# A mixture-of-experts layer on one core: first shared group scaled by itself, four of eight routers in column strips

**Profiler page.** One profiled execution on the slowest core, in us unless ns is written; L12 is line 12 of the kernel. 1 busy time (PEld: TensorE's weight loads), 2 busy tenths in 40 slices (PEclk: granted clock), 3 DMA queues, 4 the chain that ended last, 5 costly groups with the idle time before them and its releaser, 6 DMA issues.

```text
span 586.1 us, 9625 instructions
## 1 busy us (share of the span) xinstructions
PE 568.5 (97%) x2594; PEld 280.3 (48%) x2594; DVE 412.4 (70%) x911; ACT 309.3 (53%) x595; POOL 172.5 (29%) x247
## 2 busy tenths in 40 slices
PE   5899999999999999999999999999999999999997
PEld 1224746556473444444434444444444465655646
DVE  2588788777887676667566666666664278797976
ACT  2667858243535676677676666666655221122220
POOL 0000000000344233323233322333200388776850
PEclk9999999999999999999999999999999999999999
DMA  8999949835638999999999999999993677989792
GB/s 284 401 385 377 334 144 323 286 109 181 229 83 186 245 264 252 262 260 263 228 251 247 259 210 232 247 233 261 237 203 100 231 235 232 369 314 349 239 328 82
DMA packets 176545, 145.86 MB, mean 249 GB/s; under 512 B 119728, under 2 KB 136112, under 8 KB 176496
## 3 DMA queue, kind: packets, MB, share of 16 engines
q1 hardware_dynamic: 165696, 109.85, 70.1%
q0 software_dynamic: 10800, 35.40, 20.3%
HBM read 89.24 MB, written 28.05 MB: 200 GB/s over the span
## 4 chain that ended last, share of the span: by engine, by line
PE 49%; DMA 14%; DVE 13%; SPq 9%; POOL 6%; ACT 5%; issue 4%; DVEq 0%; POOLq 0%; ACTq 0%
PE bank L1248 16%; PE bank L1182 14%; PE bank L1264 9%; PE bank L1197 6%; POOL wexp L575 5%; DMA htx<-in_xT 3%; SPq L448 3%; SPq L441 3%; PE bank L1161 2%; DMA wexp<-in_xT 2%; DVE wexp L806 2%; DMA htx<-in_w_up 2%; DMA htx<-gs_t 2%; DMA area<-in_w_up 1%; DVE gs_t L976 1%
## 5 line engine op out<-in xcount | busy, mean ns | idle before, releaser
L1264 PE MATMUL bank<-wexp,htx 128*128 x426 | 103.3, 379 | 2.9 <-issue 1.8
L1248 PE MATMUL bank<-wexp,xb 128*128 x432 | 99.0, 379 | 0.7 <-issue 0.7
L1248 PE MATMUL bank<-wexp,area 128*128 x420 | 96.4, 379 | 0.0
L1182 PE MATMUL bank<-xb,swgu 128*128 128x512 f16 x384 | 83.7, 379 | 0.4 <-DVE xb L853 0.4
L536 POOL COPY idx_e<-slot_tok 128x1 int32<-128x1 int32 x71 | 14.8, 209 | 235.1 <-DVE xb L988 119.4
L1182 PE MATMUL bank<-htx,swgu 128*128 128x512 f16 x384 | 83.7, 379 | 0.0
L540 POOL DMA_INDIRECT area<-in_x,idx_e x71 | 72.4, 1019 | 13.9 <-POOL idx_e L536 10.8
L575 POOL DMA_INDIRECT wexp<-slot_rows,idx_c x64 | 70.6, 1104 | 18.4 <-issue 11.6
L1264 PEld LDWEIGHTS bank<-wexp,htx 128*128 128x128 f16 x426 | 41.0, 98 | 55.1 <-issue 7.1
L1248 PEld LDWEIGHTS bank<-wexp,xb 128*128 128x128 f16 x432 | 41.7, 98 | 53.1 <-issue 4.0
L1248 PEld LDWEIGHTS bank<-wexp,area 128*128 128x128 f16 x420 | 40.8, 98 | 50.0 <-issue 1.5
(11 more groups left out here) (157 smaller groups left out, 687.4 us busy)
## 6 DMA issues: line engine op xcount, KB each, us to landing
slot_rows<-area SPq DMA_DIRECT2D x71, 256.0 KB, 3.6
htx<-in_xT SPq DMA_DIRECT2D x5, 1024.0 KB, 10.2
wexp<-in_w_gate SPq DMA_DIRECT2D x9, 512.0 KB, 8.8
wexp<-in_w_up SPq DMA_DIRECT2D x9, 512.0 KB, 9.6
area<-in_w_down SPq DMA_DIRECT2D x9, 512.0 KB, 5.8
wexp<-in_xT SPq DMA_DIRECT2D x4, 1024.0 KB, 13.9
acc<-in_xT SPq DMA_DIRECT2D x4, 1024.0 KB, 9.2
acc<-in_x SPq DMA_DIRECT2D x4, 1024.0 KB, 5.8
```

Of the source, the lines that this page charges most:

```text
L1182: last = mm(ps[b][:, :], swgu[:, which, wp, k, m * P:(m + 1) * P], xhl[:, xp, k, :], start=n == 0, stop=n == 3 * KH - 1)
L1248: last = mm(ps_gu[b][:, :], xts[b][:, xp * KH + k, :], w, start=n == 0, stop=n == 3 * KH - 1)
L1264: last = mm(ps_y[b][:, :], hts[:, b, hp * KM + m, :], w, start=n == 0, stop=n == 3 * KM - 1)
```

**Old kernel.**

| | before |
|---|---|
| median of 3 runs | 591.35 us (591.05 to 592.6) |
| the profiled execution's own time | 587.91 us |
| its span in the profile | 586.1 us |
| TensorE busy | 568.5 us (97%) |
| VectorE busy | 412.4 us (70%) |
| ScalarE busy | 309.3 us (53%) |
| GpSimd busy | 172.5 us (29%) |
| granted TensorE clock | 0.999 |
| DMA | 145.86 MB, 249 GB/s |

**Reference program.**

```python
logits = (x @ wt.T + repeat(g @ wg.T)) / 2
scores = softmax(logits)
topk_w, topk_idx = top_k(scores, 2);  topk_w /= topk_w.sum(-1) + 1e-20
y_all[e] = (leaky(x @ w_gate[e]) * (x @ w_up[e])) @ w_down[e]
y = sum over the 2 picked experts of topk_w * y_all
p = (leaky(x @ sw_gate) * (x @ sw_up)) @ sw_down
out = x + y + p
```

**Patch.** The first group of tokens gets a scale of its own, from its own squared sum, so its split and its first two gate-up steps don't wait for the other seven groups. Those two steps are placed among the routers: the first behind router 3 (in another order of passes, so that the halves of the weights are needed one after another), the second behind router 6. Routers 0 to 3 stay plain; in routers 4 to 7 the four parts of the contraction go to four column strips of 32 (weights padded to 32 columns) and land in four ranges of partitions, and one fp32 product with a selection matrix (0.5 in column e where the partition is e modulo 32) adds the parts, halves them and brings tokens to the partitions; it takes the place of the transposes in all eight groups. The bias is added later to the tokens' logits. In VectorE's order the evictions of logits stand in front of splits. The squared sums, the loads of x and of the weights that are only measured, the first and second choice, the ranks and counts move in the order; each group of x gets another home, and the loads to measure from expert 2 on wait for the routers.

```diff
-MEASURE_A = [[gu(1)], [gu(2)], [gu(3)], [gu(4)], [gu(6)], [gu(7)]] + [[]] * 10
-MEASURE_B = [[dn(1)], [dn(2)], [dn(3)], [dn(4)], [dn(6)], [dn(7)]] + [[]] * 10
-MEASURE_DOWN = [[gu(5), dn(5)], [], [], []]
+MEASURE_A = [[], [], [gu(2)], [dn(3)], [gu(6)], [gu(7)]] + [[]] * 10
+MEASURE_B = [[], [gu(0), dn(0), gu(1), dn(1)], [dn(2), gu(3)], [gu(4)], [dn(6)], [dn(7)]] + [[]] * 10
+MEASURE_DOWN = [[dn(4), gu(5), dn(5)], [], [], []]
...
         def x_router(g):
-            at = (g - 4) * KH * GT
-            return (flat(xa), xb[:, :], htx[:, 0:2048], htx[:, 2048:4096])[g] if g < 4 else wexp[:, at:at + KH * GT]
+            if g in (0, 6, 7):
+                return {0: flat(xa), 6: hot_t[:, E_SIZE:E_SIZE + KH * GT], 7: area2[:, :]}[g]
+            at = {1: E_SIZE, 2: 3 * E_SIZE // 2, 3: 0, 4: KH * GT, 5: 2 * KH * GT}[g]
+            return wexp[:, at:at + KH * GT]
+
+        def x_home(g):
+            v = x_router(g) if g < HOMES else flat(xa)
+            return v.rearrange("p (k t) -> p k t", k=KH)
+
+        def sh(s):
+            return 0 if s < KS else 1
...
             def load_to_measure(n):
+                if n == gu(2):
+                    sp.wait_ge(lt_mm, NG)
+                    sp.wait_ge(biasin_ok, 1)
+                    sp.wait_ge(bias_mm, 1)
+                    sp.wait_ge(xsq_act, NG // 2)
+                    sp.wait_ge(xsq_dve, NG // 2)
...
+                sp.dma_start(x_router(0)[:, k * GT:(k + 1) * GT], xT_v[:, k, 0:GT]).then_inc(x1_in[k], 16)
+            for g in range(1, NG):
+                if g == 2:
+                    load_chunk(SG)
+                if g == 4:
+                    load_chunk(SU)
+                sp.dma_start(x_router(g).rearrange("p (k t) -> p k t", k=KH), xT_v[:, :, g * GT:(g + 1) * GT]
+                             ).then_inc(xt_in[g], 16)
+                if g == 1:
+                    sp.dma_start(cst[:, :], consts).then_inc(cst_in, 16)
...
+            pool.wait_ge(xsq_dve, 1)
+            nc.gpsimd.partition_all_reduce(sq_all[:, X0:X0 + 1], x_squares[:, 0:1], P, bass.bass_isa.ReduceOp.add).then_inc(x0all_ok, 1)
...
+            square_x(1)
+            square(SG)
+            high(SG)
+            square_x(3)
+            square(SU)
+            high(SU)
+            square_x(5)
+            act.wait_ge(cst_in, 48)
+            A(tri[:, :], cst[:, C_TRI:C_TRI + P], C)
+            A(ones[:, :], cst[:, C_TRI:C_TRI + P], C, bias=1.0, scale=0.0).then_inc(cast, 1)
             for g in range(EARLY):
                 for m in range(KS):
                     s = g * KS + m
+                    if s == 2:
+                        act.wait_ge(exp_in, 1)
+                        A(prob, keep, ACT.Exp).then_inc(exp_ok, 1)
...
+            def first_scale():
+                dve.wait_ge(x0all_ok, 1)
+                power(sq_all[:, X0:X0 + 1], half_exp[:, X0:X0 + 1], scale[:, X0:X0 + 1], inv[:, X0:X0 + 1]).then_inc(x0scale_ok, 1)
+                dve.wait_ge(x0scale_ok, 1)
+
+            def first_high():
+                src = x_home(0)
+                for k in range(KH):
+                    V.tensor_scalar(xhl_early[:, 0, k, :], src[:, k, :], scale[:, X0:X0 + 1], None, ALU.mult).then_inc(xhi_ok, 1)
+
+            def first_low():
+                src = x_home(0)
+                for k in range(KH):
+                    dve.wait_ge(xhi_ok, k + 1)
+                    V.scalar_tensor_tensor(xhl_early[:, 1, k, :], src[:, k, :], scale[:, X0:X0 + 1], xhl_early[:, 0, k, :],
+                                           ALU.mult, ALU.subtract).then_inc(xlo_ok, 1)
...
+            def logits_out(g):
+                dve.wait_ge(lt_mm, g + 1)
+                if g >= 2:
+                    dve.wait_ge(log_tr, g - 1)
+                rows = NE if g < STRIPS_AT else P
+                V.tensor_copy(lt[0:rows, g % 2, :], ps_lt[g % 2][0:rows, :]).then_inc(lt_ok, 1)
...
+            def bias_out():
+                dve.wait_ge(bias_mm, 1)
+                V.tensor_scalar(bias_sb[:, :, :], ps_bias[:, 0:NG * NE].rearrange("p (g e) -> p g e", e=NE), 0.5, None,
+                                ALU.mult).then_inc(bias_ok, 1)
+                dve.wait_ge(bias_ok, 1)
...
+            def first_choice():
+                dve.wait_ge(log_tr, NG)
+                dve.wait_ge(xsq_act, NG // 2)
+                by_group = logit.rearrange("p (g t) e -> p g t e", g=NG)
+                then(V.tensor_tensor(by_group, ps_log[:, 0:NC * NE].rearrange("p (g t e) -> p g t e", g=NG, e=NE),
+                                     bias_sb[:, :, :].unsqueeze(2).to_broadcast([P, NG, TPG, NE]), ALU.add))
...
+            square_x(0)
+            first_scale()
+            logits_out(0)
+            first_high()
+            logits_out(1)
+            first_low()
+            chunk_scale(SG)
+            square_x(2)
+            logits_out(2)
+            chunk_low(SG)
+            chunk_scale(SU)
+            dve.wait_ge(scale_ok, 2)
+            V.tensor_scalar(inv_sh[:, 0, :], inv[:, SG:SU + 1], inv[:, X0:X0 + 1], None, ALU.mult).then_inc(sh0_ok, 1)
+            logits_out(3)
+            chunk_low(SU)
+            square_x(4)
+            bias_terms()
+            logits_out(4)
+            dve.wait_ge(sh0_ok, 1)
             for g in range(EARLY):
                 for m in range(KS):
                     s = g * KS + m
+                    if s == 1:
+                        logits_out(5)
+                        square_x(6)
+                        logits_out(6)
+                        bias_out()
+                        logits_out(7)
                     if s == 2:
-                        counts()
+                        first_choice()
...
                     shared_h(s, m, ht_early, LOW_A[s])
-                    if s == 0:
+                    if s == 2:
                         second_choice()
-                    if s == 1:
+                        x_scale()
...
-            def logits_tr(j):
-                pe.wait_ge(lt_ok, j + 1)
+            def router(g):
+                if g:
+                    pe.wait_ge(xt_in[g], 16)
+                if g >= 2:
+                    pe.wait_ge(lt_ok, g - 1)
+                for k in range(KH):
+                    if g == 0:
+                        pe.wait_ge(x1_in[k], 16)
+                    xk = x_router(g)[:, k * GT:(k + 1) * GT]
+                    if g < STRIPS_AT:
+                        last = mm(ps_lt[g % 2][0:NE, :], wt_sb[:, k, 0:NE], xk, start=k == 0, stop=k == KH - 1)
+                    else:
+                        last = mm(ps_lt[g % 2][k * COLS:(k + 1) * COLS, :], wt_sb[:, k, :], xk, start=True, stop=True,
+                                  tile_position=(0, k * COLS))
+                last.then_inc(lt_mm, 1)
+
+            def logits_tr(g):
+                if g == 0:
+                    pe.wait_ge(cst_in, 48)
+                pe.wait_ge(lt_ok, g + 1)
+                rows = NE if g < STRIPS_AT else P
                 for t in range(TPG):
-                    c = order[j] * TPG + t
-                    last = nc.tensor.transpose(ps_log[:, c * NE:(c + 1) * NE], lt[:, j % 2, t * P:(t + 1) * P],
-                                               ident[0:NE, 0:NE])
+                    c = g * TPG + t
+                    last = mm(ps_log[:, c * NE:(c + 1) * NE], lt[0:rows, g % 2, t * P:(t + 1) * P],
+                              cst[0:rows, C_SEL:C_SEL + NE], start=True, stop=True)
                 last.then_inc(log_tr, 1)
 
-            for j, g in enumerate(order):
-                if j:
-                    pe.wait_ge(xt_in[g], 16)
-                if j >= 2:
-                    pe.wait_ge(lt_ok, j - 1)
-                for k in range(KH):
-                    if j == 0:
-                        pe.wait_ge(x1_in[k], 16)
-                    last = mm(ps_lt[j % 2][0:NE, :], wt_sb[:, k, :], x_router(g)[:, k * GT:(k + 1) * GT],
-                              start=k == 0, stop=k == KH - 1)
-                last.then_inc(lt_mm, 1)
-                if j == 0:
-                    pe.wait_ge(cst_in, 48)
-                    mm(ps_bias[0:NE, 0:NG], wg_sb[:, :], cond_sb[:, :], start=True, stop=True).then_inc(bias_mm, 1)
-                if j >= 1:
-                    logits_tr(j - 1)
-            logits_tr(NG - 1)
+            def bias_sums():
+                pe.wait_ge(biasin_ok, 1)
+                mm(ps_bias[:, 0:NG * NE], cst[0:G, C_ONE:C_ONE + P], bias_in[:, :, :].rearrange("p g e -> p (g e)"),
+                   start=True, stop=True).then_inc(bias_mm, 1)
+
+            def first_gate_up():
+                halves = ((0, ps_g[0]), (1, ps_u[0]))
+                for which, ps in halves:
+                    pe.wait_ge(hi_ok, which + 1)
+                    for k in range(KH):
+                        if which == 0:
+                            pe.wait_ge(xlo_ok, k + 1)
+                        for xp in range(2):
```

(114 more changed lines are left out.)

67 lines of the change are left out of this document (22 added, 45 removed).

**Outcome.** Slower: a run takes 1.1% more time than it did.

| | before | after |
|---|---|---|
| median | 591.62 us (591.05 to 592.6, 4 runs) | 597.38 us (596.04 to 601.44, 4 runs) |
| ratio after/before | | 1.0107, 95% interval 1.0056 to 1.0159 |
| the profiled execution's own time | 587.91 us | 596.04 us |
| its span | 586.1 us | 594.2 us |
| its mean granted TensorE clock | 0.999 | 0.989 |

The kernel became slower by 1.1%.

The account below looks back on a forecast made before the run. TensorE was taken to bound the kernel from about 17 us on; 10.8 us removed by strips, 3 us added by logits, leaving 7.5 us, less waits, gave about 4.5 to 5 us: forecast 586.5 us, range 583.0 to 591.0.

Parts of the forecast that it names:

- the strips run side by side: Late routers, four strips each: each of four routers falls from 3.60 to about 0.9 us, 10.8 us removed in all.
- the logits product costs 0.8 us: Logits step as a real fp32 product: about 0.8 us where transposes took 0.41 us, 3 us more over eight groups.
- the third gate-up starts near 47 us: TensorE in front of the shared experts: the third gate-up should start near 47 us, where it starts at 52 us before.
- 2 to 3 us of new waits in front: First two gate-ups moved between routers need ScalarE's and VectorE's splits in order: 2 to 3 us of new waits, also at last evictions.
- the 7.5 us that it names: Gain left in front after 10.8 us removed by strips and 3 us added by the logits step, before any waits.
- the splits on VectorE may hold TensorE about 1 us: Behind the third gate-up: choices delay VectorE, so the next group's four splits (2.74 us) may hold TensorE about 1 us.
- Everything after stands in one row on TensorE, so what this stretch loses, the end loses: Behind the front stretch: TensorE work follows in one row, so time lost in front is lost at the end.
- The strongest way to the other side: Late routers: fp32 strips run one after another, nothing removed, logits cost 3 us, end near 594 us; chance of slower 0.09.

**Why the prediction was wrong.**

The forecast was 586.5 us, a gain of about 5 us; the changed kernel took 597.4 us. The main cause of the measured outcome: TensorE's clock falls to 1.2 GHz in stretches that the change left thin or idle, for which the forecast had no term at all. By the granted clock of each execution the changed kernel loses 7.5 us (median of 4) against 0.6 us before (median of 13, of other sessions). At full clock the two kernels take the same within the spread, 590.5 and 589.3 us. So the slowdown of about 6 us goes with the clock. The forecast gain of about 5 us failed for other reasons: in one execution of a variant (the second gate-up dealt out in pieces between the strips, and ScalarE's four measures, the squared sums of the first expert weights, moved ahead of it) the clock never fell before the tail. It started the third gate-up 5.8 us earlier than before, had 0.5 us of that left at the slot map (64 matmuls ahead of the fourth shared group, behind the routing tables) and ended 2.4 us later than before.

Point by point:

- That the strips run side by side, 10.8 us less: right. A strip router takes 1.06 us against 3.60, 10.2 us in four. The Trainium skill, "TensorE: Matmul & The Clock Gate", section "Why this matters for your kernels", has 2.38 times for three column groups. This trace agrees that they run together: it has 3.4 times for four strips, in fp32. With all eight routers plain the kernel took 604.1 us.
- That the logits product costs 0.8 us, 3 us more in all: mis-sized. It took 1.05 us against 0.41 of the transposes, 5.1 us more over eight groups. The price came from a product with small operands (0.20 us for two instructions), and here four products make eight instructions that load 128 columns of weights to stream 8.
- That the third gate-up starts near 47 us, against 52: right wherever the clock held. It started at 46.65 us with the second gate-up dealt out between the strips, and at 46.70 us in an execution with the changed kernel's own TensorE order. In the changed kernel's profiled execution it started at 51.47 us, and the 4.8 us between are 1.3 us of the router at 18.20 (4.90 against 3.60), 0.8 us of the strip router at 37.78, 0.8 us of the product behind it, 1.35 us of the gate-up, and small pieces.
- That there are 2 to 3 us of new waits in front: nothing of the kind. In front the changed kernel's TensorE waits only for x, 7.5 us, and before it waited 8.7 us in all. That the third gate-up comes near 47 us wherever the clock holds is thus in part luck: the products cost 2 us more than forecast and the waits 2 to 3 us less.
- The sum itself slipped. From the 7.5 us that it names, its own terms (2 to 3 us of waits in front and 1 us for VectorE) leave 3.5 to 4.5 us, not 4.5 to 5.
- What the sum left out is the clock: this is the step that failed first. It took a busy TensorE for a TensorE at full speed: all durations came from a kernel whose clock was full nearly to its end, and the change turned a dense row of routers into strips of 1 us and products of 8 columns. With the second gate-up dealt out in three pieces between them, and no other edit, the loss to the clock went from 7.5 to 3.6 us and the kernel from 597.4 to 593.7 us (ratio 1.0061 against 1.0107, each to its own runs of before; the intervals overlap). With plain routers the loss was 3.6 us too, at 604.1 us. And with only ScalarE's four measures moved ahead of the second gate-up, so in the changed kernel's own TensorE order, the clock held in front in the profiled execution, and the slot map came at 137.3 us instead of 142.6. Where there was a real wait a fall followed in some executions: 1.8 us for the third group of x, 0.9 and 0.9 us for VectorE, 2.6 to 2.8 us at the experts.
- That the splits on VectorE may hold TensorE about 1 us: the step that failed beside it, by its size. From the third gate-up to the slot map the changed kernel takes 91.2 us against 86.4, and TensorE's waits for VectorE in it sum to 5.2 us (0.89, 0.92, 0.86, 1.11 and 1.46) against 0.7. The choices of 8 us in all now follow the second gate-up, behind a wait of 2.8 us for the exponential that stands behind four measures on ScalarE, and 7.5 us of VectorE stay idle before, because the eighth router waits behind that gate-up. The forecast looked at the next group alone; the lateness went on to 140 us. That VectorE had little slack, and freed buffers and so started loads later, is read from single traces. With the pieces in place and the four measures shared out, the exponential's wait went to 0.5 us, but only 1.0 us came back between the third gate-up and the slot map, and the median at full clock did not move (589.5 against 589.6 us). No run gave VectorE's lateness back as a whole, so its price in the median is not shown.
- "Everything after stands in one row on TensorE, so what this stretch loses, the end loses": too simple for a gain. With the pieces, the third gate-up started 5.4 us earlier than before, the slot map 1.2 us earlier, and the end came 7.5 us later, 3.4 us of them by falls of the clock behind the slot map.
- The strongest way to the other side was named as strips that run one after another, 594 us. The kernel did come out slower, but not for that reason: the strips do run together.

Left open: behind the slot map the changed kernel loses 4.0 us more than before, 1.7 of them by the clock, and the profiled executions of its six variants lose 2.9 to 8.7 us. At the first experts TensorE waits 2.1 to 2.8 us for a transposed tile where it waited 0.96 us, though the order of the work is the same; in each of those traces the DMA queues move next to nothing for 1 us just there and an instruction load falls 1.5 to 2 us ahead of it, where the kernel before has none (none between 165 and 194 us), which may be the cause and was not tried. And one wait in the late groups for rows gathered by expert grew from 1.05 to 2.5 us. Which of the edits made the clock better in the best variant (the pieces, and the measures shared out over two places: 591.5 us, ratio 1.0019), the pieces or the shared measures, was not separated beyond the pieces alone: 3.6 us of loss against 1.8, on two chips.

**What to carry to other kernels.**

Making one TensorE operation three times faster can be paid back by the clock if what takes its place is thin: look at the granted clock of the new stretch, and try dealing dense matmuls out between thin ones (here the same 24 matmuls, moved, went with half the loss). When a stage in front of a loaded engine gets shorter, follow that engine's order through until its next real slack, not to the next wait, and ask what its idle time ahead is waiting for. Ask also whether the end still follows the stretch that got shorter: compare starts at several marks down to the end. Read every execution's mean clock beside its time: (1 - clock) x time told in one column what the medians, with a spread of 5 us, could not.

**What the runs showed of the hardware.**

- A fall to 1.2 GHz took away 1.7 us of full clock in these traces, the longest (37.9 to 44.8 us of the changed kernel) 3.4 us. Waits from 0.8 to 2.8 us stood before most of them, and before the longest none, only strips and 8-column products. Waits as long passed without a fall elsewhere (2.64 us at the experts, 0.88 and 0.92 us in the first group). The same order on TensorE had a fall at 38 us in one execution and none in front in another, whose only edit was on ScalarE.
- Four fp32 matmuls in four column strips take 1.06 us where four one after another take 3.60 us, eight instructions both times.
- A subtraction on VectorE that reads two operands from SBUF took 3.79 us instead of 0.69 while GpSimd ran one of its own: it ended when the other had ended. The Trainium skill, "SBUF — State Buffer", section "SBUF: two separate sides", has VectorE and GpSimd share a pair of ports that one instruction holds to its end, also against a VectorE instruction with two SBUF inputs when GpSimd reads SBUF; the trace agrees (GpSimd's 4.52 us ended at 51.13 us, VectorE's at 51.68).
